# A decoder layer on one core: loops written out, row maxima copied from SBUF to SBUF, and the opening of the delta stage in another order

## The chip, the cores and the metric

The kernel runs on one core of one Trainium2 chip. The metric is the device time of one execution in microseconds, the median over several runs. Three runs of the kernel before gave 4286.59, 4286.80 and 4287.48 us.

## What is computed

The reference is one decoder layer on x of 8 x 256 x 512 (float32), cut here to what matters:

```
x = x + delta_attention(layernorm(x))          # 16 key heads, 2 value heads each, sequences of 512 steps
        # qkv, z = projections; causal convolution of 4 taps; k normalized
        # per step: delta = (v - k.S) * beta ; S = S * decay + k (x) delta ; o = q.S
        # out = rmsnorm(o) * silu(z) @ W_out.T
x = x + cross_attention(layernorm(x), ctx, mask)   # 16 heads of 16 channels, 8 batches
        # q, k, v projections, softmax(mask * q.k / 4 - (1 - mask) * 1e6) * mask, times v
x = x + ffn(layernorm(x))                      # silu(x W1.T) * (x W3.T), Walsh-Hadamard of 2048, W2
```

All products are made in float32 precision, most of them as three products of rounded parts (`w_hi` and `w_lo`, `xh` and `xl`).

## The kernel before

The program is written by hand for each engine: every instruction stands in the order in which its engine runs it, and events (semaphores, class `Event`) tell when data is there. A wait counts up to round times events per round. Where the round is a loop's variable, the count is computed in registers of the engine; where it is a number of the program text, it is a constant.

**Delta stage (`delta_net`).** The outer loop runs over 16 heads (`HK`), the inner one over 4 sections (`NSEC`) of 512 token columns. A section s does its own recurrence as a blocked triangular inverse in 6 levels (`lv`, LEVELS = 7), while it already makes the projections, convolutions, norms and scans of section s+1 and the output product of section s-1. `run` (L1006 to L1021) writes heads 0 and 15 out and puts heads 1 to 14 into a hardware loop (`Fori`) on PE, DVE and ACT; SP and GpSimd (POOL) are written out for all heads. A section on PE begins with the transposes of the values (`pe_values`, L439). Each engine has a prologue for the first section: SP loads the first four of eight weight pieces (`w_raw`, L1028) and then the rows of decays. ACT rounds a weight piece (`act_weights`, L740), DVE makes the rest of it (`dve_weights`, L745), and PE projects (`pe_project`, L406) as soon as a piece is split. ACT takes each product out (`act_conv`, L612 and L615), DVE runs the three other taps (`dve_conv`, L811), the guard and the normed keys (L823, L827), four scans of the decays (`dve_decays`, L835) and the tables (`dve_a`, L843). In the prologue DVE first waits for `pads` (cleared borders, POOL L1061 to L1063) and `ones_set` (12 copies that preset the buffers `x_l`, POOL L1066).

**Cross attention (`cross_attention`).** The work is cut into 16 units (u): a batch and half of its heads (f = 0 or 1). A unit has 32 steps (n). At each step PE makes a product of scores for the output (`pe_scores`, L1384) and, 30 steps ahead, one for the maxima (`pe_pass1`, L1360); DVE takes the maximum of each row (L1614), ACT the exponential (L1546). The maximum is not subtracted by an engine: its negative, rounded (`mxh`) plus rest (`mxl`), is put into rows 126 and 127 of the stacked queries `q_stack`, where the keys hold ones, so that the score product subtracts it. Every 8 steps a group g (0 to 3) of 8 x 128 maxima is turned by PE (L1372), rounded by ACT (`act_max`, L1493) and split by DVE (L1618). ACT then sends the two parts to DRAM (`act_max_out`, L1504, two DMAs), waits until they have landed there, and fetches them into the two rows (`act_max_in`, L1510, one DMA). Scores of step 0 wait for groups 0 and 1, those of step 16 for groups 2 and 3. SP loads the stacked queries and keys for coming units (`stack`, L1247, `stack_masks`, L1255): eight 128 KB DMAs and two small ones for each half (e = 0, 1) of a unit. The weights of the third stage are prepared on the side. `batches` (L1193) puts units 2 to 13 into a hardware loop of two units on PE, ACT and DVE.

**Feed-forward (`feed_forward`).** PE is written out; ACT, DVE and SP have hardware loops.

## Time and profile before

| what | us |
|---|---|
| median of the three runs | 4286.80 |
| the profiled execution, as timed | 4285.89 |
| its span | 4284.1 |
| PE busy | 3929.7 |
| DVE busy | 2938.0 |
| ACT busy | 2431.1 |
| POOL busy | 630.9 |

The span is what the profiler saw between the first and the last instruction. Times in the rows below count from its start. PE is the matmul side of TensorE and PEld its weight load; SPq and ACTq are DMAs issued by SyncE and ScalarE. "Idle before" is the time in which an engine had nothing to run, put down to what ended it; "issue" means that the profile shows nothing that was waited for.

### The profile page before, as it was taken

What the parts mean: (1) busy time and instruction counts of PE and PEld (TensorE: products, weight loads), DVE (VectorE), ACT (ScalarE), POOL (GpSimd) and SP (SyncE); (2) the same over time, 40 slices, a digit from 0 to 9 for tenths busy, and PEclk for the clock granted to TensorE, in tenths of its full rate; (3) what the DMA queues carried; (4) which work ended last, traced back from release to release, by engine and by line L of the source; (5) the groups of instructions that cost most, each with busy time, mean ns of one, the idle gap of its engine ahead of it and who ended that gap; (6) DMA issues with size and microseconds to landing.
All of it is one profiled execution on the core that took longest, in us unless ns stands there. A gap on an engine that the chain in (4) does not pass through costs nothing. (4 is left out here: it accounts for less than half of the span.)

```text
span 4284.1 us, 75444 instructions
## 1 busy us (share of the span) xinstructions
PE 3929.7 (92%) x26288; PEld 2918.3 (68%) x26288; DVE 2938.0 (69%) x5022; ACT 2431.1 (57%) x4813; POOL 630.9 (15%) x585
## 2 busy tenths in 40 slices
PE   3899999999999999999999999995798989699998
PEld 2677777777777777777777777773444444488886
DVE  3788888887887878888888888884555555422222
ACT  2677677776676767767677767762345454411111
POOL 0000000000000000000000000002346554400110
PEclk8999999999999999999999999997899999899999
DMA  2010111010100101011010110002656665210001
GB/s 77 16 43 26 34 36 34 26 39 20 38 31 26 43 17 44 26 34 36 16 44 26 34 36 33 27 16 58 106 99 108 105 113 90 81 43 10 20 15 40
DMA packets 156748, 188.82 MB, mean 44 GB/s; under 512 B 13340, under 2 KB 97052, under 8 KB 156348
## 3 DMA queue, kind: packets, MB, share of 16 engines
q1 hardware_dynamic: 153916, 182.62, 18.1%
q8 instruction: 229, 3.75, 0.4%
q10 hardware_dynamic: 2432, 1.05, 0.2%
q14 instruction: 171, 1.40, 0.1%
HBM read 151.31 MB, written 30.15 MB: 42 GB/s over the span
## 5 line engine op out<-in xcount | busy, mean ns | idle before, releaser
L406 PE MATMUL pj<-xh,w_hi 128*128 128x512 f32 x1536 | 684.1, 445 | 16.8 <-DVE w_lo L745 16.5
L406 PE MATMUL pj<-xh,w_lo 128*128 128x512 f32 x1536 | 607.4, 395 | 0.0
L406 PE MATMUL pj<-xl,w_hi 128*128 128x512 f32 x1536 | 601.0, 391 | 0.0
L1056 POOL TENSOR_TENSOR silu_z<-silu_z,exp_z 128x512 f32<-128x512 f32 x128 | 185.2, 1468 | 2643.6 <-ACT exp_z L632 2643.6
L1614 DVE TENSOR_REDUCE row_max<-s 128x1 f32<-128x512 f32 x512 | 340.8, 686 | 281.6 <-PE s L1360 278.4
L1546 ACT ACTIVATE probs<-s 128x512 f32<-128x512 f32 x512 | 293.1, 595 | 325.2 <-PE s L1384 321.1
L406 PEld LDWEIGHTS pj<-xh,w_hi 128*128 128x128 f32 x1536 | 291.0, 189 | 65.6 <-DVE w_lo L745 17.0
L406 PEld LDWEIGHTS pj<-xh,w_lo 128*128 128x128 f32 x1536 | 288.7, 188 | 66.0
L406 PEld LDWEIGHTS pj<-xl,w_hi 128*128 128x128 f32 x1536 | 292.2, 190 | 50.1 <-issue 14.8
L1384 PE MATMUL s<-q_stack,k_stack 128*128 128x512 f32 x512 | 251.9, 494 | 72.6 <-DMA q_stack<-row_maxima 68.3
L811 DVE SCALAR_TENSOR_TENSOR conv_v<-conv_in,conv_w_section,conv_v 128x512 f32<-128x512 f32 x384 | 287.8, 750 | 10.7 <-ACT conv_v L615 1.6
L612 ACT ACTIVATE conv_in<-pj 128x512 f32<-128x512 f32 x256 | 153.8, 601 | 209.6 <-PE pj L406 95.0
L686 ACT ACTIVATE t_and_u<-tp 128x512 f16<-128x512 f32 x320 | 190.9, 597 | 121.4 <-PE tp L499 120.5
L835 DVE TENSOR_TENSOR_SCAN decays<-decays,beta_diag 128x386 f32<-128x386 f32 x256 | 243.7, 953 | 0.0
L1360 PE MATMUL s<-k_stack,q_stack 126*128 126x512 f32 x512 | 228.6, 449 | 16.0 <-DMA k_stack<-mask_stack 9.2
L623 ACT ACTIVATE exp_z<-pj 128x512 f32<-128x512 f32 x128 | 76.4, 597 | 276.7 <-PE pj L406 276.7
L462 PE MATMUL pj<-wo_hi,u_final 128*128 128x512 f32 x512 | 224.1, 438 | 5.4 <-ACT u_final L661 5.2
L891 DVE TENSOR_TENSOR x_all<-x_all,pj 128x512 f32<-128x512 f32 x256 | 174.0, 684 | 79.2 <-PE pj L462 78.2
L1384 PEld LDWEIGHTS s<-q_stack,k_stack 128*128 128x128 f32 x512 | 98.4, 193 | 181.9 <-ACT probs L1546 90.6
L462 PE MATMUL pj<-wo_lo,u_final 128*128 128x512 f32 x512 | 202.3, 395 | 0.0
L899 DVE TENSOR_TENSOR v_tok<-v_tok,delta_first 128x512 f32<-128x512 f32 x128 | 88.6, 692 | 165.5 <-ACT delta_first L718 151.9
L1920 DVE TENSOR_TENSOR f_silu<-f_lin,f_silu 128x512 f32<-128x512 f32 x64 | 44.1, 689 | 230.2 <-PE f_lin L1851 230.2
(257 smaller groups left out, 9925.5 us busy)
## 6 DMA issues: line engine op xcount, KB each, us to landing
w_raw<-in_w_in SPq DMA_DIRECT2D x128, 256.0 KB, 6.2
decays<-decay_by_head SPq DMA_DIRECT2D x64, 512.0 KB, 3.8
decays<-decay_by_head SPq DMA_DIRECT2D x64, 256.0 KB, 5.1
q_stack<-qk_parts SPq DMA_DIRECT2D x128, 128.0 KB
k_stack<-qk_parts SPq DMA_DIRECT2D x128, 128.0 KB
f_raw<-in_f_w SPq DMA_DIRECT2D x32, 256.0 KB, 2.6
x_all<-in_x SPq DMA_DIRECT2D x4, 1024.0 KB, 9.9
source<-in_ctx SPq DMA_DIRECT2D x8, 512.0 KB
```

What stands on the lines that cost most here:

```text
L406: mm = pe.matmul(pj[j % 2][:, :], a[:, j, k * P:(k + 1) * P], b[:, k, bp * WIN:(bp + 1) * WIN], start=(n == 0), stop=(n == 3 * KT - 1))
L462: mm = pe.matmul(pj[i % 2][:, :], a[p][:, i * P:(i + 1) * P], b[:, p, :], start=(n == 0), stop=(n == 3 * PV - 1))
L612: act.activation(cin[j % 2][:, :, TAPS - 1:], pj[j % 2][:, :].rearrange("p (b t) -> p b t", b=2), ACT.Copy)\
L686: act.activation(half_pair(c, lv), tu_bank[c][:, :].rearrange("p (a n i) -> p a n i", a=2, i=1 << lv), ACT.Copy)\
L811: dve.scalar_tensor_tensor(out=out, in0=cin[j % 2][:, :, tap:tap + SEQ], scalar=conv_t[:, j * TAPS + tap:j * TAPS + tap + 1], in1=out, op0 ...
L835: dve.tensor_tensor_scan(dec[:, i, :], dec[:, i, :], beta_diag[:, i, :], 0.0, ALU.mult, ALU.add).then_inc(E["dec"].sem, 1)
L891: dve.tensor_tensor(y_all[:, 4 * bp + i, :], y_all[:, 4 * bp + i, :], pj[i % 2][:, :], ALU.add).then_inc(E["yadd"].sem, 1)
L1056: pool.tensor_tensor(sz[p][:, :], sz[p][:, :], ez[p][:, :], ALU.mult).then_inc(E["sz"].sem, 1)
L1360: pe.matmul(s1[n % 2][:, :], qs[f][0:R_MAX, h, tt * P:(tt + 1) * P], ks[f][0:R_MAX, h, :], start=True, stop=True).then_inc(E["s1"].sem, 1)
L1384: pe.matmul(s2[n % 2][:, :], ks[f][:, h, st * P:(st + 1) * P], qs[f][:, h, :], start=True, stop=True).then_inc(E["s2"].sem, 1)
L1546: act.activation(pt[:, n % RP, :], s2[n % 2][:, :], ACT.Exp).then_inc(E["ex"].sem, 1)
L1614: dve.reduce_max(mx[g % 2][:, i:i + 1], s1[n % 2][:, :], AX_X).then_inc(E["rm"].sem, 1)
```

## The change

Three things are changed. (1) The hardware loops of the delta stage, of cross attention and of the feed-forward stage are written out in the program text, so that the loop's branch and the registers for counts are gone. (2) `act_max_out` and `act_max_in` are replaced by `act_max_rows`: four DMAs of 4 x 128 numbers, each from `mxh` or `mxl` straight into one of the two rows for one head. They are issued where the DMAs to DRAM stood, and the rounding of a group waits for the four DMAs of the group before it. (3) The prologue of the delta stage is put in another order on PE, ACT and DVE; the wait for `ones_set` moves to the first section, and so does `dve_weights` of pieces 4 to 7, to level 3.

```diff
@@ -585,9 +585,10 @@
         def pe_prologue(pe):
             first = Section(0, 0)
             for j in range(GATE):
+                if j == VALUE + 1:
+                    pe_norms(pe, first)
                 for half in range(2):
                     pe_project(pe, first, 0, j, 0, None, half)
-            pe_norms(pe, first)
             E["kss"].wait(pe, first, 0)
             for i in range(4):
                 pe_kq(pe, first, i)
@@ -766,17 +767,19 @@
 
         def act_prologue(act):
             first = Section(0, 0)
+            for j in range(RING):
+                act_weights(act, 0, j)
             act.wait_ge(pads, 5)
             for q in range(NM):
                 act_beta(act, first, q)
-            for j in range(RING):
-                act_weights(act, 0, j)
-            for j in range(GATE):
-                act_conv(act, first, j)
+            act_conv(act, first, KEY)
+            act_conv(act, first, QUERY)
+            act_square(act, first, None)
+            act_conv(act, first, VALUE)
+            act_norms(act, first)
+            act_conv(act, first, VALUE + 1)
             for j in range(RING, PIECES):
                 act_weights(act, 0, j)
-            act_square(act, first, None)
-            act_norms(act, first)
 
         def act_epilogue(act, s, hk):
             act_out_squares(act, s)
@@ -914,7 +917,12 @@
             if nxt:
                 dve_conv_weights(dve, t, nhk)
                 dve_beta(dve, t, nbp, nhk)
+            if not prev:
+                dve.wait_ge(ones_set, 2 * (LEVELS - 1))
             for lv in range(1, LEVELS):
+                if lv == 3 and not prev:
+                    for j in range(RING, PIECES):
+                        dve_weights(dve, 0, j)
                 if lv in (5, 6) and prev:
                     dve_y(dve, s + -1, prev[1], 2 * lv - 9)
                 for c in range(2 if lv < WIDE else 0):
@@ -977,20 +985,19 @@
 
         def dve_prologue(dve):
             first = Section(0, 0)
-            dve.wait_ge(pads, 4)
-            dve.wait_ge(ones_set, 2 * (LEVELS - 1))
+            dve_beta(dve, first, 0, 0)
             dve_conv_weights(dve, first, 0)
-            dve_beta(dve, first, 0, 0)
             for j in range(RING):
                 dve_weights(dve, 0, j)
-            for j in range(GATE):
-                dve_conv(dve, first, j)
-            for j in range(RING, PIECES):
-                dve_weights(dve, 0, j)
-            dve_norm_guard(dve, first)
-            dve_normed(dve, first)
+            dve.wait_ge(pads, 4)
             for q in range(NM):
                 dve_decays(dve, first, q)
+            dve_conv(dve, first, KEY)
+            dve_conv(dve, first, QUERY)
+            dve_norm_guard(dve, first)
+            dve_conv(dve, first, VALUE)
+            dve_normed(dve, first)
+            dve_conv(dve, first, VALUE + 1)
             for b in range(2):
                 for c in range(2):
                     dve_a(dve, first, b, c)
@@ -1012,10 +1019,8 @@
                     section(eng, Section(hk, bp), bp, hk, prev, nxt, first, not last)
 
             prologue(eng)
-            head(0, True, False)
-            with eng.Fori(1, HK - 1) as hk:
-                head(hk, False, False)
-            head(HK - 1, False, True)
+            for hk in range(HK):
+                head(hk, hk == 0, hk == HK - 1)
             epilogue(eng, Section(HK - 1, NSEC - 1), HK - 1)
 
         def load_weights(sp, hk, pieces):
@@ -1173,7 +1178,6 @@
         h_buf = [m.sb(f"had_buf{i}", [P, FC * HC]) for i in range(2)]
         h_hi, h_lo = (m.sb(n, [P, FC * HC], F32R) for n in ("had_hi", "had_lo"))
         parts_d = nc.dram_tensor("qk_parts", [2, 2, 2, P, HID], F32).ap()
-        max_d = nc.dram_tensor("row_maxima", [2, 2, 8, P], F32).ap()
         s2 = [m.ps(f"s2_{i}") for i in range(2)]
         s1 = [m.ps(f"s1_{i}") for i in range(2)]
         av = [m.ps(f"av{e}") for e in range(2)]
@@ -1181,7 +1185,7 @@
...
-            s1=STEPS, rm=STEPS, mt=4, mxh=4, mxl=4, mr0=32, mr1=32, mw=128, sw=64, s2=STEPS, ex=STEPS,
+            s1=STEPS, rm=STEPS, mt=4, mxh=4, mxl=4, mr0=128, mr1=128, sw=64, s2=STEPS, ex=STEPS,
@@ -1193,13 +1197,8 @@
         def batches(eng, start, unit):
 
             start(eng)
-            for f in range(2):
-                unit(eng, f, 0, f, True, True)
-            with eng.Fori(1, BATCH - 1) as b:
-                for f in range(2):
-                    unit(eng, b * 2 + f, b, f, True, True)
-            for f in range(2):
-                unit(eng, (BATCH - 1) * 2 + f, BATCH - 1, f, f == 0, False)
+            for u in range(UNITS):
+                unit(eng, u, u // 2, u % 2, u < UNITS - 1, u < UNITS - 2)
 
         @block.sync
         def _(sp):
@@ -1374,8 +1373,8 @@
         def pe_scores(pe, u, f, n):
 
             if n % 16 == 0:
-                E["mr0"].wait(pe, u, n + 15)
-                E["mr1"].wait(pe, u, n + 15)
+                E["mr0"].wait(pe, u, 4 * n + 63)
+                E["mr1"].wait(pe, u, 4 * n + 63)
             if n >= 2:
                 E["ex"].wait(pe, u, n - 2)
             else:
@@ -1487,28 +1486,20 @@
         def act_max(act, u, g):
             E["mt"].wait(act, u, g)
             if g == 0:
-                E["mw"].wait_before(act, u)
+                E["mr1"].wait_before(act, u)
             else:
-                E["mw"].wait(act, u, 32 * g - 1)
+                E[f"mr{1 - g % 2}"].wait(act, u, 64 * (g // 2 if g % 2 == 0 else g // 2 + 1) - 1)
             act.activation(mxh[:, :], turn[0:8, 0:P], ACT.Copy, scale=-1.0).then_inc(E["mxh"].sem, 1)
 
-        def act_max_out(act, u, g):
+        def act_max_rows(act, u, f, g):
 
             E["mxh"].wait(act, u, g)
             E["mxl"].wait(act, u, g)
-            if g >= 2:
-                E[f"mr{g % 2}"].wait(act, u, 15)
-            else:
-                E[f"mr{g % 2}"].wait_before(act, u)
+            h0 = 4 * (g % 2) + g // 2
             for i, part in enumerate((mxh, mxl)):
-                act.dma_start(max_d[g % 2, i], part[:, :].bitcast(F32)).then_inc(E["mw"].sem, 16)
-
-        def act_max_in(act, u, f, g):
-
-            E["mw"].wait(act, u, 32 * g + 31)
-            h0 = 4 * (g % 2) + g // 2
-            act.dma_start(qs[f][R_MAX:R_MAX + 2, h0:h0 + 3:2, :].bitcast(F32),
-                          max_d[g % 2].rearrange("o (h q) t -> o h (q t)", h=2)).then_inc(E[f"mr{g % 2}"].sem, 16)
+                for j in range(2):
+                    act.dma_start(qs[f][R_MAX + i:R_MAX + i + 1, h0 + 2 * j, :].bitcast(F32).rearrange("r (q t) -> r q t", t=P),
+                                  part[4 * j:4 * j + 4, :].bitcast(F32)).then_inc(E[f"mr{g % 2}"].sem, 16)
 
         def act_out(act, u, e):
             E["av"].wait(act, u, 4 * e + 3)
@@ -1528,9 +1519,7 @@
                     act_part(act, u, i)
             for g in range(3):
                 act_max(act, 0, g)
-                act_max_out(act, 0, g)
-                if g < 2:
-                    act_max_in(act, 0, 0, g)
+                act_max_rows(act, 0, 0, g)
 
         def act_unit(act, u, b, f, has1, has2):
             for n in range(STEPS):
@@ -1548,20 +1537,14 @@
                     act_down_weights(act, u)
                 if n in (11, 14) and has2:
                     act_part(act, u + 2, n // 14)
-                if n == 4:
-                    act_max_in(act, u, f, 2)
-                elif n == 3:
+                if n == 3:
                     act_max(act, u, 3)
                 elif n == 5:
-                    act_max_out(act, u, 3)
-                elif n == 12:
-                    act_max_in(act, u, f, 3)
+                    act_max_rows(act, u, f, 3)
                 elif n in (11, 19, 27) and has1:
                     act_max(act, u + 1, n // 8 - 1)
                 elif n in (13, 21, 29) and has1:
-                    act_max_out(act, u + 1, n // 8 - 1)
-                elif n in (20, 28) and has1:
-                    act_max_in(act, u + 1, 1 - f, n // 8 - 2)
+                    act_max_rows(act, u + 1, 1 - f, n // 8 - 1)
             if not has1:
                 act_out(act, u, 1)
 
@@ -1818,7 +1801,7 @@
             load(0, True)
             for g in range(2, GROUPS):
                 load_down(sp, g)
-            with sp.Fori(1, GROUPS) as g:
+            for g in range(1, GROUPS):
                 load(g, False)
 
         @block.gpsimd
@@ -1901,8 +1884,7 @@
                         E["down"].wait_before(act, r)
                     act.activation(h_hi[c % 2][:, :], hid[:, :], ACT.Copy).then_inc(E["hhi"].sem, 1)
 
-            slices(0)
-            with act.Fori(1, GROUPS * NW) as r:
+            for r in range(GROUPS * NW):
                 slices(r)
 
         @block.vector
@@ -1926,8 +1908,7 @@
                     for t in range(4):
                         dve.tensor_tensor(x_all[:, 4 * w + t, :], x_all[:, 4 * w + t, :], acc[t][:, :], ALU.add)\
                            .then_inc(E["out"].sem, 1)
-            group(0)
-            with dve.Fori(1, GROUPS) as g:
+            for g in range(GROUPS):
                 group(g)
 
 
```

How the order moves, at three places.

DVE, the opening of the delta stage, before (`w_lo`, `wo_lo` are the rests of weight pieces, `rnorm` the guard, `decays` the scans, `a_t` the tables):

```order
L798 TENSOR_SCALAR conv_w_section<-conv_w 128x16
L792 TENSOR_SCALAR beta_section<-beta 128x8
L745 TENSOR_TENSOR w_lo<-w_raw,w_hi 128x512 x4
L811 SCALAR_TENSOR_TENSOR conv_k<-conv_in,conv_w_section,conv_k 128x512 x3
L811 SCALAR_TENSOR_TENSOR conv_q<-conv_in,conv_w_section,conv_q 128x512 x3
L811 SCALAR_TENSOR_TENSOR conv_v<-conv_in,conv_w_section,conv_v 128x512 x6
L745 TENSOR_TENSOR w_lo<-w_raw,w_hi 128x512 x2
L745 TENSOR_TENSOR wo_lo<-w_raw,wo_hi 128x512 x2
L823 TENSOR_SCALAR rnorm<-ms 128x512
L827 TENSOR_TENSOR k_normed<-conv_k,rnorm 128x512
L835 SCALAR_TENSOR_TENSOR decays<-decays,beta_diag 128x386 x4
```

and of the change:

```order
L795 TENSOR_SCALAR beta_section<-beta 128x8
L801 TENSOR_SCALAR conv_w_section<-conv_w 128x16
L746 TENSOR_TENSOR w_lo<-w_raw,w_hi 128x512 x4
L838 SCALAR_TENSOR_TENSOR decays<-decays,beta_diag 128x386 x4
L814 SCALAR_TENSOR_TENSOR conv_k<-conv_in,conv_w_section,conv_k 128x512 x3
L814 SCALAR_TENSOR_TENSOR conv_q<-conv_in,conv_w_section,conv_q 128x512 x3
L826 TENSOR_SCALAR rnorm<-ms 128x512
L814 SCALAR_TENSOR_TENSOR conv_v<-conv_in,conv_w_section,conv_v 128x512 x3
L830 TENSOR_TENSOR k_normed<-conv_k,rnorm 128x512
L814 SCALAR_TENSOR_TENSOR conv_v<-conv_in,conv_w_section,conv_v 128x512 x3
```

The scans went ahead of the convolutions, guard and normed keys in between them, and the four later weight pieces are gone from here.

ACT, cross attention, steps 3 to 8 of unit 0 (`probs` are the exponentials), before:

```order
L1493 ACTIVATE neg_max_hi<-turn 8x128 [waits x_mw,x_mt]
L1546 ACTIVATE probs<-s_0 128x512 [waits x_s2]
L1510 DMA q_stack<-row_maxima 2x2x512 [waits x_mw]
L1546 ACTIVATE probs<-s_1 128x512 [waits x_s2]
L1504 DMA row_maxima<-neg_max_hi 8x128 [waits x_mr1,x_mxl,x_mxh]
L1504 DMA row_maxima<-neg_max_lo 8x128
```

and of the change:

```order
L1492 ACTIVATE neg_max_hi<-turn 8x128 [waits x_mr0,x_mt]
L1535 ACTIVATE probs<-s_0 128x512 [waits x_s2]
L1535 ACTIVATE probs<-s_1 128x512 [waits x_s2]
L1501 DMA q_stack<-neg_max_hi 1x4x128 [waits x_mxl,x_mxh]
L1501 DMA q_stack<-neg_max_hi 1x4x128
L1501 DMA q_stack<-neg_max_lo 1x4x128 x2
```

Three DMAs at two places became four at one, and the rounding waits on `x_mr0` (rows landed in `q_stack`) instead of `x_mw` (parts landed in DRAM).

PE, from the last products of section 3 of head 0 to the first of head 1; before, with the loop's entry:

```order
L579 MATMUL xp<-b_t,v_tok 128x256
L581 MATMUL xp<-b_t,v_tok 128x128
L1016 UNCONDITIONAL_BRANCH
L1016 ISA
L59 REGISTER_ALU
L439 MATMUL pj<-consts,conv_v 128x128 x8
```

and of the change:

```order
L579 MATMUL xp<-b_t,v_tok 128x256
L581 MATMUL xp<-b_t,v_tok 128x128
L439 MATMUL pj<-consts,conv_v 128x128 x8
L447 MATMUL tp<-square,ones 128x512
```

The matmuls are the same; branch and register instructions are gone.

## Rows read from the trace of the kernel before

**Rows 1.** Windows of four stages: busy of each engine, granted clock, DMA share, GB/s

```profile
85.10:124.90 39.80, 18.84 (x67) 14.55 (x68) 20.65 (x32) 14.45 (x28) 8.19 (x17) 0.70 0.23 73
295.40:2751.60 2456.20, 2370.80 (x18259) 1850.75 (x18258) 2032.57 (x3474) 1725.44 (x3472) 161.72 (x113) 1.00 0.10 32
3023.00:3655.30 632.30, 566.06 (x2690) 299.11 (x2691) 371.56 (x632) 312.56 (x612) 328.28 (x334) 0.94 0.58 101
3733.00:4284.10 551.10, 535.10 (x2304) 434.21 (x2304) 131.90 (x192) 78.73 (x128) 60.57 (x61) 0.99 0.10 30
```

**Rows 2.** Timeline of PE, where sections of the delta stage begin: start, length

```profile
209.50 1.04 PE L439 MATMUL pj<-consts,conv_v 128*128 128x128 f32 x8
...
252.88 1.04 PE L439 MATMUL pj<-consts,conv_v 128*128 128x128 f32 x8
...
295.43 1.04 PE L439 MATMUL pj<-consts,conv_v 128*128 128x128 f32 x8
...
2751.58 1.04 PE L439 MATMUL pj<-consts,conv_v 128*128 128x128 f32 x8
...
2794.54 1.04 PE L439 MATMUL pj<-consts,conv_v 128*128 128x128 f32 x8
...
2838.52 1.04 PE L439 MATMUL pj<-consts,conv_v 128*128 128x128 f32 x8
```

**Rows 3.** Waits from 296 to 2751 us: total, times, longest

```profile
DVE i_minus_a L866 <- issue: 30.4, 13, 2.5
...
PE pj L439 <- issue: 12.8, 13, 1.4
```

**Rows 4.** Timelines and DMA issues, the opening of the delta stage and its first section

```profile
w_raw<-in_w_in SPq DMA_DIRECT2D x8, 256.0 KB, 3.4
...
86.62 6.72 POOL L1066 COPY x_l<-ident 128x512 f16<-128x512 f16 x12
93.45 0.17 DVE L798 TENSOR_SCALAR conv_w_section<-conv_w 128x16 f32<-128x16 f32 x1 [16.08 <-POOL x_l L1066]
...
96.15 2.17 ACT L740 ACTIVATE w_hi<-w_raw 128x512 fp32r<-128x512 f32 x4
...
97.54 0.79 PE L406 MATMUL pj<-xh,w_hi 128*128 128x512 f32 x1 [16.52 <-DVE w_lo L745]
...
119.63 3.51 DVE L835 TENSOR_TENSOR_SCAN decays<-decays,beta_diag 128x386 f32<-128x386 f32 x4
...
124.86 1.04 PE L439 MATMUL pj<-consts,conv_v 128*128 128x128 f32 x8
...
137.24 0.76 DVE L925 TENSOR_TENSOR x_l<-xp,half_mask 128x256 f16<-128x256 f32 x2 [0.18 <-PE xp L483]
```

**Rows 5.** Waits of the whole execution, PE for row maxima

```profile
PE s L1384 <- DMA q_stack<-row_maxima: 68.3, 15, 8.9
```

**Rows 6.** Timeline of PE and windows, cross attention at the start of units 2 and 3

```profile
3107.00 0.76 PE L1384 MATMUL s<-q_stack,k_stack 128*128 128x512 f32 x1 [5.55 <-DMA q_stack<-row_maxima]
...
3148.84 0.47 PE L1384 MATMUL s<-q_stack,k_stack 128*128 128x512 f32 x1 [2.64 <-DMA q_stack<-row_maxima]
...
3107.00:3113.50 6.50, 6.50 (x27) 3.99 (x28) 1.38 (x2) 1.19 (x2) 0.00 (x0) 0.56 0.96 110
...
3148.80:3154.30 5.50, 5.46 (x27) 3.62 (x28) 1.29 (x2) 1.08 (x2) 2.25 (x2) 0.69 0.54 151
```

**Rows 7.** Timeline of the queues of SP and ACT, end of unit 1; then the start phase

```profile
3095.06 0.64 SPq L1255 DMA_DIRECT2D k_stack<-mask_stack  x1
...
3098.90 0.60 ACTq L1510 DMA_DIRECT2D q_stack<-row_maxima  x1
...
3099.70 0.27 ACTq L1504 DMA_DIRECT2D row_maxima<-neg_max_hi  x1
...
3012.26 0.27 ACT L1493 ACTIVATE neg_max_hi<-turn 8x128 fp32r<-8x128 f32 x1 [10.62 <-DMA row_maxima<-neg_max_lo]
```

**Rows 8.** DMA queues, 3023 to 3107 us, units 0 and 1, written out already

```profile
q8 instruction: 3, 0.05, 0.3%
q14 instruction: 3, 0.02, 0.1%
```

## The prediction

> **What bounds the kernel now.** I read four views. First the windows by stage [rows 1]: the heads 1 to 14 of the delta stage take 2456 us at a granted clock of 1.00 with PE busy 97% of it, cross attention from its first score takes 632 us with PE busy 90% and a clock of 0.94, and the feed-forward stage 551 us with PE busy 97%. PE is therefore the bound nearly everywhere, and an edit is worth what it takes out of PE's idle time or gives back of its clock. Then the timeline of PE at the section starts [rows 2] and the waits within heads 1 to 14 [rows 3], which show what a loop costs. Then the opening of the delta stage [rows 4], where PE stands idle for 16.5 us. Last the waits and the queues of cross attention [rows 5 to 7], where PE waits 68.3 us in 15 places for the row maxima. The profiled execution took 4285.89 us, 0.9 less than the median of the runs; I sum against it and add 0.9 at the end.
>
> **Loops of the delta stage: 36 us.** Sections 2 and 3 of head 0 and sections 0 and 1 of head 15 are written out already and do the same work as their fellows in the loop. By their starts [rows 2] they take 43.38 (252.88 less 209.50), 42.55 (295.43 less 252.88), 42.96 (2794.54 less 2751.58) and 43.98 us (2838.52 less 2794.54), 172.87 together. Heads 1 to 14 run from 295.43 to 2751.58, 175.44 each. The difference, 2.57, times 14 is 36.0 us. The waits tell where it lies: at 13 passes from the loop's end to its beginning DVE stood 30.4 us, 2.3 each, and PE 12.8 us in front of its first transposes, for nothing the profile can name [rows 3]. The 30.4 is the lower bound of this term, 38 the upper, if the register instructions cost a little inside the sections too. The register instructions by themselves I put at nothing: PE is at 97% and its sequencer runs ahead; if that cover were gone, they could only add to the gain. SP and POOL were written out before.
>
> **Loops elsewhere: 0.** In the feed-forward stage PE, written out before and after, is busy 535.1 of 551.1 us [rows 1], and ACT and DVE are busy 79 and 132 us of it, so what their loops cost lies beside PE. In cross attention the loop's passes lie in PE's wait for row maxima.
>
> **Opening of the delta stage: 14 us.** DVE waits until 93.45 for the 12 presets of POOL (86.62 to 93.34), then ACT writes eight diagonals and only at 96.15 rounds the first weight piece, and PE begins at 97.54 [rows 4]. The weights were there much earlier: issued at 85.15, a weight DMA of this stretch lands in 3.4 us [rows 4], so at 88.5. In the new order ACT rounds the first piece at once (2.17 us for four, 0.54 each), DVE needs about 0.65 for its rest, and PE begins at 89.8, 7.7 us earlier. From PE's first product to the first transposes (124.86) it is 27.3 us now. In that stretch the scans (3.51 us) and the weight pieces 4 to 7 on DVE (four of 0.65) stand between convolutions and tables; in the new order the scans run while PE makes its first product, and guard and normed keys sit between convolutions. That takes off 3.5 + 2.6 + about 1.6 for ACT's round trip, 7.7 us more: the transposes begin at about 109.5. What is given back: the weight pieces now stand in section 0 ahead of `x_l` of level 3, which has an idle of only 0.18 us in front of it [rows 4]. So up to 2.4 of the 2.6 us reach it; six projection products of PE (some 1.4 us) lie between its sending and its use, which leaves 1 to 2.4. 15.4 less 1.5 is 14. Bounds: 11, if DMA and diagonals come later than reckoned, and 16. The presets themselves are off the path: done at 93.34, wanted in section 0.
>
> **Row maxima: 76 us.** The wait at score step 0 ends with the fetch of group 1. It is issued at 3098.90 and ends PE's wait at 3107.00, 8.1 us later [rows 6, 7], behind SP's stack transfers (DMA share 0.96 [rows 6]). In the new order the direct DMAs of group 1 leave at step 21, where the DMAs to DRAM left; those had landed by 3098.90, as the fetch waits for them. PE would reach step 0 at about 3101.7. So this wait goes, all 15 times: 68.3 us [rows 5].
> The clock comes with it. After the wait of 5.55 us PE works 6.5 us at 0.56 of full clock, after 2.64 us 5.5 us at 0.69 [rows 6]; the same work at full clock is 6.5 x 0.56 = 3.6 and 5.5 x 0.69 = 3.8 us. Even units gain 2.9, odd ones 1.7, times seven each is 32. I take 28, as the weight loads and the waits for ACT don't shrink with it; bounds 0 (the clock falls all the same) and 32.
> Then what is late next: rounding of group 3 at step 3 now waits until the four DMAs of group 2, issued at step 29 (3099.70 [rows 7]), are in `q_stack`. ACT reaches that point near 3107.2; the last of the four goes out near 3100.4, and with the 8.1 us of the fetch it lands at 3108.5. Behind it on ACT stand all exponentials of the unit, and PE waits for those. That is 1.3 us in the seven even units, 9 us together; odd units have less traffic (wait 2.64 instead of 5.55). In the start phase one rounding waits 10.62 us for a DMA of the group before [rows 7]; group 2, sent there, lands when the fetch of group 1 lands now, so ACT stops at step 3 of unit 0 for about 6 us. Issue: two DMAs of 0.27 us and a fetch of 0.60 become four, which nothing before shows in this shape. At 0.27 each, near the two whose source they share, they take 1.1 us in one place where ACT has 0.6 to 1.2 us of room; I count 0.3 us of delay per unit, 5 us. At 0.60 each, the fetch's price, it would be rival C.
> 68.3 + 28 - 9 - 6 - 5 = 76. Bounds 30 (rival B) and 97 (no stall at all). The next stack transfer is the cover that could give way: its last DMA goes out at 3095.06 [rows 7], with 8.1 us it lands at 3103.2, and PE wants it at step 2, near 3105. It holds by 2 us.
>
> **Sum.** 36 + 14 + 76 = 126. 4285.9 - 126 = 4159.9, plus 0.9: **4161 us**.
>
> **Rivals.**
> A, the forecast.
> B, the wait moves to ACT. Four DMAs need longer through the crowded engines than two, say 2 us more, and every rounding that waits for landed rows stops ACT: even units 3.3 us, odd 1, 30 us in all, the start 6; and the clock still falls (28 lost). Cross attention then gives 68.3 - 30 - 6 = 32, the total is 82: 4205 us. For it: fetch latency of 8.1 us and 10.62 us for one DMA [rows 7]. Against: three rows of DMAs in each group go, and the late group is wanted only at step 16.
> The Trainium skill, DMA: Bandwidth & Descriptors, section "Queues, rings and completion order", says that a DMA engine takes a packet from each queue with work in turn. By it every one of ACT's four DMAs may have to wait a packet of SP's, which speaks for this rival.
> C, issue costs 0.60 us each. 4 x 0.60 = 2.4 against the 0.55 of the pair before; 0.9 of the excess uncovered in each of 60 groups is 54 us: 4161 + 54 = 4215.
> D, the loops of the delta stage give nothing, since written-out code pays at its own block ends what the loop paid in one place: 4161 + 36 = 4197. Against it are the four written-out sections in rows 2.
> E, slower. In cross attention the written-out code must be fetched while the DMA engines are full. Units 0 and 1 fetch 3 + 3 blocks of instructions [rows 8]; for the 12 units of the loop that would be 36 fetches. If an engine has run dry at each and the fetch takes the 8.1 us of a small DMA there, it costs 292 us: 4453. It decides from 16 such stops on (126 / 8.1). Against: units 0 and 1 are written out, fetch those six blocks, and PE's idle in them is the same wait for row maxima as in the loop. The Trainium skill, Runtime: NRT & Kernel Launch, section "Instruction fetch mechanics", has the next block fetched while the present one runs, so by it no engine would run dry here.
>
> **Chances.** A 0.60, B 0.20, C 0.07, D 0.06, E 0.04, no change that can be told 0.03 (a measurement of this kernel tells 0.2%, 8.6 us, from none). Low end: 36 + 2, 16 and 97 give 151, 4136; with 6 us for small waits of ACT and DVE that vanish with the registers, 4130. High end 4212, which takes in B and D; C and E are outside. Faster 0.93, same 0.03, slower 0.04.
>
> **What would show it.** Heads 1 to 14 at 172.9 us each, no "issue" idle in front of the first transposes: the loops. PE's first product near 90 and the first transposes near 109: the opening. No wait of PE for `q_stack` DMAs at step 0, units of about 37 us instead of 42.7, a granted clock near 1.0 through cross attention, ACT's rounding waiting 1 us in even units: the row maxima. Direct DMAs of 0.6 us in ACT's queue would show C, roundings that wait over 3 us B. The forecast is wrong if the units stay over 40 us or if heads 1 to 14 stay at 175.

## The result, and the profile after

The changed kernel took **4265.61 us** (median, 4258.96 to 4268.49), the kernel before beside it 4286.59 (4284.69 to 4287.48). The ratio is 0.9955, with a 95% interval of 0.9943 to 0.9967: 21 us faster, where 126 were forecast. The profiled execution took 4265.61 us as well, with a span of 4263.8.

Windows by stage of the kernel after: start and end, length, busy time of PE, PEld, DVE, ACT and POOL, granted clock, DMA share, GB/s. They answer to [rows 1]: opening, heads 1 to 14, cross attention from the first score to the start of unit 15, where the third window of before ends too. The last two belong to one place in cross attention, taken up below. (A share counts each packet in the stretch in which it starts, so it can exceed 1.)

```profile
85.10:110.98 25.88, 18.05 (x66) 13.82 (x67) 21.25 (x28) 14.79 (x28) 11.36 (x17) 0.80 0.33 112
282.70:2703.80 2421.10, 2363.15 (x18258) 1850.56 (x18257) 2045.69 (x3474) 1719.69 (x3472) 168.20 (x113) 1.00 0.10 32
2968.90:3632.30 663.40, 574.22 (x2692) 293.17 (x2690) 376.51 (x633) 306.87 (x612) 326.33 (x334) 0.93 0.58 98
3141.60:3149.00 7.40, 5.78 (x29) 2.40 (x29) 4.35 (x7) 3.31 (x7) 2.90 (x3) 1.00 1.06 118
3154.30:3157.70 3.40, 3.40 (x15) 1.56 (x15) 1.05 (x2) 0.61 (x2) 0.00 (x0) 0.50 1.08 122
```

The opening went from 39.8 to 25.9 us and the heads from 2456.2 to 2421.1, as forecast. Units 0 to 14 of cross attention grew from 632.3 to 663.4 us where some 556 were forecast (632.3 less 76): PE is busy 574.2 of it and idle 89.2 (before 566.1 and 66.2).

Timeline of PE and of the other engines in the opening and at the section starts, kernel after (answers to [rows 2, 4]):

```profile
87.21 9.89 POOL L1071 COPY x_l<-ident 128x512 f16<-128x512 f16 x12
88.47 1.26 ACT L741 ACTIVATE w_hi<-w_raw 128x512 fp32r<-128x512 f32 x2 [1.45 <-DMA w_raw<-in_w_in]
90.08 0.79 PE L406 MATMUL pj<-xh,w_hi 128*128 128x512 f32 x1 [8.47 <-DVE w_lo L746]
94.35 4.41 DVE L838 TENSOR_TENSOR_SCAN decays<-decays,beta_diag 128x386 f32<-128x386 f32 x4 [1.28 <-DMA decays<-decay_by_head]
...
110.98 1.04 PE L439 MATMUL pj<-consts,conv_v 128*128 128x128 f32 x8
154.21 1.04 PE L439 MATMUL pj<-consts,conv_v 128*128 128x128 f32 x8
...
282.71 1.04 PE L439 MATMUL pj<-consts,conv_v 128*128 128x128 f32 x8
...
2703.84 1.04 PE L439 MATMUL pj<-consts,conv_v 128*128 128x128 f32 x8
```

The first weight piece is rounded at 88.47 (forecast 88.5), PE begins at 90.08 (89.8), and the first transposes come at 110.98 instead of 124.86 (109.5). Heads 1 to 14 take 2703.84 less 282.71, that is 172.94 each (172.9). At the start of head 15 the kernel is 2751.58 less 2703.84 = 47.7 us ahead. All that is lost is lost behind it. Section 1 of head 0 began at 166.95 in the kernel before:

```profile
166.95 1.04 PE L439 MATMUL pj<-consts,conv_v 128*128 128x128 f32 x8
```

Waits of the kernel after, 2960 to 3665 us: total, times, longest.

```profile
PEld s L1383 <- ACT probs L1535: 152.0, 213, 6.4
PE s L1383 <- ACT probs L1535: 78.9, 75, 5.5
ACT neg_max_hi L1492 <- DMA q_stack<-neg_max_lo: 56.8, 16, 12.2
PEld s L1383 <- DMA q_stack<-neg_max_lo: 54.7, 30, 2.8
DVE neg_max_lo L1601 <- ACT neg_max_hi L1492: 39.9, 17, 6.0
ACT probs L1535 <- issue: 24.8, 13, 1.9
PE s L1383 <- DMA q_stack<-neg_max_lo: 7.0, 3, 2.3
```

PE's wait of 68.3 us for row maxima [rows 5] is down to 7.0. In its place ACT waits 56.8 us in 16 places before it rounds, for rows of the group before to land, and PE waits for ACT's exponentials. Two of the 16 are long, one ahead of the first score and one at step 3 of unit 0:

```profile
2967.05 0.27 ACT L1492 ACTIVATE neg_max_hi<-turn 8x128 fp32r<-8x128 f32 x1 [12.17 <-DMA q_stack<-neg_max_lo]
...
2982.52 0.27 ACT L1492 ACTIVATE neg_max_hi<-turn 8x128 fp32r<-8x128 f32 x1 [7.29 <-DMA q_stack<-neg_max_lo]
```

The other 14 stand at step 27 of a unit and last 1.3 to 4.1 us, 37.3 together. Before, the same rounding waited 14.7 us for parts to land in DRAM, 10.6 of them ahead of the first score.

The 54.7 us (PEld) and 7.0 us (PE) that the profile puts down to `q_stack<-neg_max_lo` are not spent on rows. The program's order shows it. The scores of step 0 need groups 0 and 1. They also wait for the exponentials of step 31, which ACT makes after it has rounded group 2 at step 27, and it may round group 2 only when group 1 has landed. Groups 2 and 3 have landed in the same way before step 16.

The form of the direct DMAs: duration in ns (smallest, median, largest), first and last start, for each of the two parts.

```profile
L1501 ACTq DMA_DIRECT2D q_stack<-neg_max_hi x124: 580/580/613, 2967.7 to 3639.3; - x124
L1501 ACTq DMA_DIRECT2D q_stack<-neg_max_lo x124: 580/580/649, 2968.9 to 3640.5; - x124
```

Each holds ACT's queue 0.58 us, not the 0.27 of [rows 7]. Both effects meet at steps 27 to 31 of a unit. Timeline of ACT and its queue, end of unit 3:

```profile
3137.68 0.25 ACT L1492 ACTIVATE neg_max_hi<-turn 8x128 fp32r<-8x128 f32 x1
...
3139.20 1.21 ACTq L1501 DMA_DIRECT2D q_stack<-neg_max_hi  x2
3140.44 1.19 ACTq L1501 DMA_DIRECT2D q_stack<-neg_max_lo  x2
3141.67 1.78 ACT L1535 ACTIVATE probs<-s 128x512 f32<-128x512 f32 x3 [2.31 <-PE s L1383]
...
3148.96 0.27 ACT L1492 ACTIVATE neg_max_hi<-turn 8x128 fp32r<-8x128 f32 x1 [2.85 <-DMA q_stack<-neg_max_lo]
3149.13 1.05 ACT L1535 ACTIVATE probs<-s 128x512 f32<-128x512 f32 x2
3149.62 1.19 ACTq L1501 DMA_DIRECT2D q_stack<-neg_max_hi  x2
3150.84 1.19 ACTq L1501 DMA_DIRECT2D q_stack<-neg_max_lo  x2
3152.08 1.08 ACT L1535 ACTIVATE probs<-s 128x512 f32<-128x512 f32 x2 [1.90 <-issue]
```

and of PE in the same place:

```profile
3149.76 0.50 PE L1383 MATMUL s<-q_stack,k_stack 128*128 128x512 f32 x1 [1.66 <-ACT probs L1535]
...
3153.31 0.47 PE L1383 MATMUL s<-q_stack,k_stack 128*128 128x512 f32 x1 [2.35 <-ACT probs L1535]
```

The four DMAs of group 1 are issued by 3141.6. ACT comes to the rounding of group 2 (step 27) at 3146.1 and stands there 2.85 us, until 3148.96: the rows land about 7.3 us after the last was issued, at a DMA share of 1.06 (fourth window above), beside the last of SP's stack transfers and the transfers that follow them. Then four DMAs in a row hold ACT's sequencer from 3149.62 to 3152.03, and exponentials that PE wants come behind them. PE stands 1.66 and 2.35 us. Behind it the granted clock is 0.50, the lower of its two levels, from 3154.3 to 3157.7 (last window above). The prediction put such waits into step 3 of the even units and none at step 27; beyond unit 0 none came at step 3.

### The profile page after: what moved, and what is told of

It reads as the page before. It is cut to its first block and busy times, and to the rows that moved or that the text cites. A ratio compares the mean times of both kernels' runs of the same rounds, so it can differ in the third digit from the quotient of the medians.

```text
span 4263.8 us, 69187 instructions
## 1 busy us (share of the span) xinstructions
PE 3933.2 (92%) x26288; PEld 2913.2 (68%) x26288; DVE 2957.9 (69%) x5022; ACT 2419.9 (57%) x4813; POOL 638.7 (15%) x585
```

## The experiments

All were timed in 3 rounds against the kernel before, which took 4284.3, 4283.1 and 4282.3 us in the three sets. Each starts from the changed kernel unless its text says otherwise. "A group" is the row maxima of two heads. Two causes are at stake. *Issue* is the time for which ACT's sequencer is held by the DMAs that it starts. *Landing* is the time until their rows are in `q_stack`, for which the next rounding waits. The diffs are cut to the lines that carry the edit; "..." marks lines left out within them.

**e1_dram_rows: the changed kernel with the way through DRAM put back.**

```diff
                 elif n in (13, 21, 29) and has1:
-                    act_max_rows(act, u + 1, 1 - f, n // 8 - 1)
+                    act_max_out(act, u + 1, n // 8 - 1)
+                elif n in (20, 28) and has1:
+                    act_max_in(act, u + 1, 1 - f, n // 8 - 2)
```

> The changed kernel with the way of the row maxima through DRAM put back, loops written out and opening reordered as changed. Both theories of the loss in cross attention (issue of the direct DMAs, waits for their landing) say that the 48 us won before cross attention come through in full: 4286.6 - 48 = 4238 us, with PE's wait for row maxima back at about 68 us. If instead the written-out loop of cross attention costs the time, this kernel keeps that cost and stays near 4266 us.

Measured 4234.48 us (4233.68 to 4237.56), ratio 0.9884 (0.9867 to 0.9900): 31 us under the whole change. Its waits name what the change had taken away (total, times, longest):

```profile
PE s L1384 <- DMA q_stack<-row_maxima: 69.1, 15, 9.3
```

So the direct rows take this wait away and still cost 31. Everything else in the change is worth 50 (43 to 57 by the interval).

**e2_two_buffers: `mxh` and `mxl` doubled.** The tiles and their uses by index are left out of the cut. Rounding of a group waits for the landing of the group before last.

```diff
-            if g == 0:
-                E["mr1"].wait_before(act, u)
+            if g < 2:
+                E[f"mr{g}"].wait_before(act, u)
             else:
-                E[f"mr{1 - g % 2}"].wait(act, u, 64 * (g // 2 if g % 2 == 0 else g // 2 + 1) - 1)
-            act.activation(mxh[:, :], turn[0:8, 0:P], ACT.Copy, scale=-1.0).then_inc(E["mxh"].sem, 1)
+                E[f"mr{g % 2}"].wait(act, u, 63)
+            act.activation(mxh[g % 2][:, :], turn[0:8, 0:P], ACT.Copy, scale=-1.0).then_inc(E["mxh"].sem, 1)
```

> The changed kernel with two buffers each for the parts of the maxima, so that the rounding of a group waits for the rows of the group before last, not of the last. Landing theory: the waits of the rounding (56.8 us in all, 2 to 3 at step 27 of each unit) vanish, and with them the gap of 3.4 us between steps 29 and 30 falls to 1.7: 30 us from that, 5 from unit 0, and up to 28 if the clock no longer falls: 4203 to 4231 us. Issue theory: ACT stands as long in its four DMAs as before, the waits only lie beside that; the time falls by less than 10 us, to 4256 or above, and the gap of 3.0 us from step 31 to step 0 stays.

Measured 4211.08 us (4210.51 to 4212.50), ratio 0.9829 (0.9813 to 0.9846). No rounding waits for landed rows any more, and from the scores of step 29 to those of step 30 it is 1.7 us in every unit, where the changed kernel had about 3.4 in most. The wait is worth 54.5 us here, in the range of the landing theory and far from that of the issue theory.

**e3_two_dmas: one buffer, but two DMAs of 8x128 for a group instead of four of 4x128.** The stacks hold the four even heads first, so that the two heads of a group are neighbours. For it SP's stack transfers write another place in SBUF, and PE takes the heads in that order. SP's queue moves the same in units 0 to 14: 35928 packets in the changed kernel and 35969 here, which take 56.8% of 663.4 us and 66.5% of 578.0, that is 377 and 384 us of the engines.

```diff
-                for j in range(2):
-                    act.dma_start(qs[f][R_MAX + i:R_MAX + i + 1, h0 + 2 * j, :].bitcast(F32).rearrange("r (q t) -> r q t", t=P),
-                                  part[4 * j:4 * j + 4, :].bitcast(F32)).then_inc(E[f"mr{g % 2}"].sem, 16)
+                act.dma_start(qs[f][R_MAX + i:R_MAX + i + 1, 2 * g:2 * g + 2, :].bitcast(F32).rearrange("r h (q t) -> r (h q) t", t=P),
+                              part[:, :].bitcast(F32)).then_inc(E[f"mr{g % 2}"].sem, 16)
```

> The changed kernel with the heads of a unit stored even ones first, so that the two heads of a group lie side by side and two DMAs of 8 x 128 numbers do the work of four of 4 x 128; one buffer as in the changed kernel. Issue theory: with 8 source partitions a DMA costs 0.27 us as the ones to DRAM did, a group 0.55 instead of 2.4 us, and the gaps at steps 15, 23 and 31 (0.7, 1.1 and 2.4 us over their old length) go: 4.2 us in 15 units is 63, so 4203 us. If the price belongs to the single target row, each costs 0.58, a group 1.2 us, and half of it goes, 4235. Landing theory: the waits stay as they are; no more than 15 us, 4250 or above.

Measured 4179.75 us (4177.36 to 4182.04), ratio 0.9758 (0.9742 to 0.9775), a larger gain (85.9 us) than any of its three cases. The form of its DMAs:

```profile
L1499 ACTq DMA_DIRECT2D q_stack<-neg_max_hi x62: 627/627/660, 2969.0 to 3552.9; - x62
L1499 ACTq DMA_DIRECT2D q_stack<-neg_max_lo x62: 627/627/1894, 2969.6 to 3553.6; - x62
```

and the line of its waits that was 56.8 us in the changed kernel:

```profile
ACT neg_max_hi L1492 <- DMA q_stack<-neg_max_lo: 40.6, 16, 10.9
```

A DMA of eight source rows costs 0.63 us, one of four 0.58: the price does not go by the source's rows. The rounding still waits, and ends sooner since half as many DMAs have to be issued and to land. Each DMA costs about what the case of 4235 us took, but that case had no shorter rounding waits in it. How much of the gain is the shorter issue and how much the earlier landing can't be told from this run.

**e4_both: e2 and e3 together.**

> Two buffers and two DMAs per group together. If the two costs are the whole loss, cross attention comes to what I had forecast for the change: 48 + 76 us and the stalls of 15 us less, 4286.6 - 139 = 4148 us, clock near 1.0 through the units. If something else takes their place (the next stack transfer at step 2, the clock), it stays above 4190 us and the waits name it.

Measured 4153.70 us (4152.01 to 4156.51), ratio 0.9698 (0.9682 to 0.9714): 131 us under the kernel before beside it, 111.9 under the changed kernel's median, and so faster than both. Windows of units 0 to 14, of e1, e2, e3 and e4 in that order, columns as above:

```profile
2978.30:3608.20 629.90, 563.21 (x2691) 296.81 (x2691) 372.45 (x632) 312.88 (x612) 326.93 (x334) 0.94 0.58 102
```

```profile
2968.50:3579.00 610.50, 551.80 (x2690) 283.31 (x2691) 373.37 (x632) 306.84 (x612) 327.26 (x334) 0.98 0.64 106
```

```profile
2970.10:3548.10 578.00, 542.04 (x2692) 285.63 (x2690) 373.61 (x633) 310.13 (x612) 326.88 (x334) 0.98 0.68 112
```

```profile
2966.50:3523.00 556.50, 536.20 (x2691) 284.31 (x2691) 371.18 (x632) 310.94 (x612) 327.95 (x334) 1.00 0.70 117
```

The work of PE is the same in all (about 2690 matmuls), so differences of its busy time are put down to the clock here: in these units it stands at the lower level for 92 us in the changed kernel, for 20 each in e2 and e3, and not at all in e4. The rest is idle: 574 and 89 us in the changed kernel, 552 and 59 in e2, 542 and 36 in e3, 536 and 20 in e4. Of the 107 us between the changed kernel and e4, 38 are clock and 69 idle time. The two costs are not a sum: going from four DMAs to two gives 85.9 us with one buffer and 57.4 with two; the second buffer gives 54.5 with four DMAs and 26.0 with two. Together they cost 28.5 us more than one by one (111.9 less 57.4 and 26.0).

With two buffers no rounding waits, so the step from e2 to e4 is the price of the issue. It lies where the DMAs are issued. Scores of steps 23 and 24 in unit 7, first of e2, then of e4:

```profile
3286.22 0.40 PE L1383 MATMUL s<-q_stack,k_stack 128*128 128x512 f32 x1
...
3287.92 0.50 PE L1383 MATMUL s<-q_stack,k_stack 128*128 128x512 f32 x1 [1.07 <-ACT probs L1535]
```

```profile
3256.97 0.40 PE L1383 MATMUL s<-q_stack,k_stack 128*128 128x512 f32 x1
...
3257.59 0.50 PE L1383 MATMUL s<-q_stack,k_stack 128*128 128x512 f32 x1
```

In the median of the units the distance from step 23 to 24 goes from 1.70 to 0.61 us, from 15 to 16 from 1.57 to 0.92, from 31 to 0 from 2.59 to 1.47, and from 7 to 8 from 1.11 to 0.91. That is 3.06 us a unit and 46 of the 54 us by which the windows differ. It leaves little to the other order of the heads.

**e5_rows_only, e6_opening_only, e7_delta_loops_only: the kernel before with one part of the change each.** e5 has only the direct rows, all loops kept: as in the change, `act_max_out` and `act_max_in` become `act_max_rows`.

```diff
-                    act_max_out(act, u + 1, n // 8 - 1)
-                elif n in (20, 28) and has1:
-                    act_max_in(act, u + 1, 1 - f, n // 8 - 2)
+                    act_max_rows(act, u + 1, 1 - f, n // 8 - 1)
```

e6 has only the new order of the opening, as in the change; of DVE:

```diff
             for j in range(RING):
                 dve_weights(dve, 0, j)
-            for j in range(GATE):
-                dve_conv(dve, first, j)
...
+            dve.wait_ge(pads, 4)
             for q in range(NM):
                 dve_decays(dve, first, q)
+            dve_conv(dve, first, KEY)
+            dve_conv(dve, first, QUERY)
```

e7 writes out the heads of the delta stage and nothing else:

```diff
             prologue(eng)
-            head(0, True, False)
-            with eng.Fori(1, HK - 1) as hk:
-                head(hk, False, False)
-            head(HK - 1, False, True)
+            for hk in range(HK):
+                head(hk, hk == 0, hk == HK - 1)
```

> The kernel before with the direct DMAs of the row maxima alone, all loops and the opening as before. Issue and landing theory: this part alone makes the kernel slower, by what separates the changed kernel from the one with the way through DRAM put back, 4265.6 - 4234.5 = 31 us, so 4286.6 + 31 = 4318 us. If the loss needed the written-out loop of cross attention, the time is at or under 4286.6.

> The kernel before with the new order of the opening of the delta stage alone. PE's first transposes move from 124.9 to 111 us, section 0 takes 1.1 us longer, so 12.8 us less: 4273.8 us. A rival: part of the 13 us is lost again in later sections or in the clock, 4280.

> The kernel before with heads 1 to 14 of the delta stage written out, nothing else. By the sections: 175.44 down to 172.93 us a head, 14 times 2.5 = 35 us less: 4251.6 us. If the loops of cross attention had a price too, this one and the opening alone would add up to less than the 52 us that the kernel with the way through DRAM has won; if not, 35 + 13 = 48 of them.

Measured: e5 4312.07 us (4310.37 to 4313.90), ratio 1.0065 (1.0049 to 1.0082); e6 4272.08 (4267.91 to 4272.94), 0.9971 (0.9958 to 0.9983); e7 4249.73 (4245.93 to 4254.13), 0.9919 (0.9903 to 0.9936). The product of the three ratios is 0.9954, the ratio of the whole change 0.9955: the parts add up, and the loops that were written out in cross attention and feed-forward give nothing that can be told. With the four intervals taken together this holds within 0.3%. The feed-forward stage takes 551.2 us from its first product to the end, where it took 550.9. The direct rows by themselves are a loss with the loops kept too, and in e5 the rounding waits 55.4 us in 15 places.

**e8_spread: e4 with the second DMA of a group one step later.** In e4 a gap of 1.5 us stays between the scores of step 31 and of the next unit's step 0.

```diff
-                elif n in (13, 21, 29) and has1:
-                    act_max_rows(act, u + 1, 1 - f, n // 8 - 1)
+                elif n in (13, 21, 29, 14, 22, 30) and has1:
+                    act_max_rows(act, u + 1, 1 - f, n // 8 - 1, (1 - n % 2,))
```

> The kernel with two buffers and two DMAs per group, with the second of the two DMAs sent one step later. Issue theory: two issues of 0.63 us in a row hold ACT from step 29 to 30 and leave a gap of 1.5 us at step 31; apart they lie beside an exponential of 0.6 each, and the gap falls to about 0.9: 0.6 in 15 units, 9 us less than 4153.7, so 4145. If that gap is not made by the issue but by something else (landing, the row maxima of DVE), nothing changes: 4152 to 4156.

Measured 4153.74 us (4151.46 to 4155.30), the time of e4, and the gap is still 1.4 us. Two DMAs in a row are not what makes it.

**e9_step_zero: e4, where a unit's first two steps wait for the two last steps of the unit before one by one.** The first pass waits for its row maxima in the same finer way; that product stands two steps earlier, and the gap in question is that of the scores.

```diff
             if n >= 2:
                 E["ex"].wait(pe, u, n - 2)
-            else:
-                E["ex"].wait_before(pe, u)
...
+            elif not is_first(u):
+                E["ex"].wait(pe, u - 1, STEPS - 2 + n)
```

> e4_both (two DMAs per group, two buffers), and at step 0 of a unit PE waits for the exponentials (and at its first-pass step 0 for the row maxima) of step 30 of the unit before, whose buffer it takes, and no longer for those of step 31. e8_spread has shown that the gap of 1.5 us between the scores of step 31 and step 0 isn't made by the two DMAs in ACT's queue. Theory now: it is this wait, which asks for one exponential more than the buffer needs. At step 0 of the unit that begins at 3228.26 the exponentials of steps 30 and 31 end at about 3227.6 and 3228.1; so the gap falls from 1.5 to about 0.9, in 15 units 8 us, half of it given back where ACT paces the next steps: 4146, with 4142 to 4150. Rival, as the waits of the trace put it (PE's weight load at step 0 behind the landing of neg_max_lo): the gap stays at 1.5 and the time at 4152 to 4156.

Measured 4148.87 us (4146.95 to 4150.20), ratio 0.9690 (0.9674 to 0.9706). Timelines of PE at a start of a unit, first of e4, then of e9:

```profile
3226.79 0.40 PE L1383 MATMUL s<-q_stack,k_stack 128*128 128x512 f32 x1
...
3228.26 0.47 PE L1383 MATMUL s<-q_stack,k_stack 128*128 128x512 f32 x1 [0.83 <-ACT probs L1533]
```

```profile
3188.13 0.39 PE L1383 MATMUL s<-q_stack,k_stack 128*128 128x512 f32 x1
...
3189.13 0.47 PE L1383 MATMUL s<-q_stack,k_stack 128*128 128x512 f32 x1 [0.38 <-ACT probs L1533]
```

The gap falls from 1.5 to 1.0 us, in every unit, and the windows of units 0 to 14 from 556.5 to 551.3, by 5 us, which is also what the medians show (4.8). So e4's step 0 waited for one exponential more than its buffer needed. It is the fastest version of the study, 3.1% under the kernel before, though its ratio and that of e4 have intervals that overlap: its gain over e4 rests on the trace.

## Why the prediction was wrong

The forecast was 4161 us with a range from 4130 to 4212; 4265.61 is outside. Its sign was right, and so were two of the three terms. The step that failed is the row maxima.

**Loops of the delta stage, 36 us (30 to 38): held.** 175.44 less 172.94 is 2.50 us a head, 35.0 in fourteen; alone in e7 it is worth 35 (0.81% of 4284). The waits of DVE and PE for nothing the profile can name at the head of the loop are gone. Rival D falls.

**Opening, 14 us (11 to 16): held, 12.7** (166.95 less 154.21). The transposes come 13.9 us earlier, and section 0 takes 43.2 us (154.21 less 110.98) instead of 42.1 (166.95 less 124.86), so 1.1 are given back where 1.5 were reckoned. What came out otherwise: the scans, now first, wait 1.28 us for the decays' DMA and take 4.41 us instead of 3.51. That is 2.2 us, and DVE runs from the scans to the tables with hardly a gap, so it is the likely cause of the 1.5 us by which the transposes miss 109.5; no run tried it apart. Alone in e6 the opening gives 12.4 (0.29%).

**Loops elsewhere, 0: held** (product of the ratios, within 0.3%). Rival E falls with it: in units 0 to 15 the changed kernel fetches 23 blocks of instructions on one queue and 23 on the other, and e1, which has the same written-out loops, needs 629.9 us for units 0 to 14 where before needed 632.3.

**Row maxima, 76 us (30 to 97): this step failed.** It came out at about 28 us lost (e5, 1.0065), outside even its bounds. Units 1 to 13 take 42.3 to 46.8 us, where the prediction called itself wrong above 40. By its own terms:

- "So this wait goes, all 15 times": PE's wait for the row maxima at step 0 did go, all of it by the program's order.
- "At 0.27 each, near the two whose source they share": the term of 5 us was sized by the wrong row. They cost 0.58 each, so 2.4 us stand together in ACT's queue for each group where 0.59 stood. The near price was the fetch, whose target is `q_stack` as well (0.60 in [rows 7]); it had been kept for rival C, at a chance of 0.07. With two buffers, so without a wait in the rounding, halving the number of DMAs is worth 57.4 us (e2 to e4), against 54 for all of rival C's excess and 5 in the sum. For 60 groups it is 0.96 us a group, and the queue is held 1.2 us less in each (2.4 less 1.25).
- "Then what is late next: rounding of group 3 at step 3": the rounding before it was left out. With one buffer every rounding waits for the group before it, and that of group 2 at step 27 asks for DMAs issued at step 21, in the crowd of SP's transfers. The forecast took from the old kernel that group 1's DMAs had landed by 3098.90, but there they numbered two, and wrote to DRAM. Ahead of the first score ACT waits 12.2 us, near the 10.6 of before. At step 3 of unit 0 it waits 7.3, where the sum had 6. At step 27 it waits 37.3 us in 14 units, where the sum had nothing, and the 9 us at step 3 of the even units did not come. The second buffer takes these waits away, and the time falls by 54.5 us.
- "The clock comes with it": it did not come with the change, since PE still stands at steps 29 to 0. It came in e2 to e4: the mean granted clock of the changed kernel and of these is 0.93, 0.98, 0.98 and 1.00, and PE's busy time in e4 is 30 us under that of before (566.1 less 536.2), where 28 were counted. In e4 the direct rows are worth 80.8 us (against e1), near the 76. The change as written could not reach it.
- The start: unit 0 takes 50.3 us (3019.22 less 2968.88), 11 more than before; the rounding of its group 3 waits 7.3 of them. The first score comes 7.5 us sooner after the first product of pass 1, which had not been reckoned.

Rivals B and C had these two mechanisms, at 44 and 54 us. They were treated as alternatives with chances of their own, 0.20 and 0.07. Nothing in either excludes the other, and both mechanisms came true, B's at another step than it named. Their sum, 4161 + 44 + 54 = 4259, is seven short of the measured time, but that is luck in part: from e4 (4153.7) one buffer costs 26.0, four DMAs cost 57.4, and the two together 28.5 more. The range took in B alone, left C just outside at 4215, and never reached the two. The sign of the row maxima alone was wrong too: no case had them below nothing.

The prediction named the Trainium skill, DMA: Bandwidth & Descriptors, section "Queues, rings and completion order", as speaking for B: an engine takes packets from its queues in turn. No run here shows the turns; what the trace shows is that DMAs of 2 KB of rows take some 7 us to land beside transfers that keep the engines busy (share 1.06). It also named the Trainium skill, Runtime: NRT & Kernel Launch, section "Instruction fetch mechanics", against E, and e1 shows no cost of code fetched in cross attention. The Trainium skill, DMA: Bandwidth & Descriptors, section "Issuing engines are not separate DMA queues", calls the time in which a sequencer initiates a DMA usually small relative to the DMA. The trace agrees, 0.58 against some 7 us, and yet it was what cost most (57 to 86 us against 26 to 54 for the wait), since ACT's exponentials stood behind it.

## What to carry to other kernels

- Price the issue of a DMA on an engine that also computes by the row whose **target** is like it, and count it in a block: four of 0.58 us ahead of work that another engine waits for at every step are a real cost, even if the transfer itself is off the path.
- When a hop through memory is cut, ask of each source buffer how long it is now held. A write to DRAM freed it early; a direct write holds it until the crowded engines have delivered. A second 8x128 buffer was worth 26 to 54 us.
- Rivals that don't exclude each other need their sum as a case of its own, and a range that reaches to it.

## What the runs showed of the hardware

- A DMA from ACT whose target is one row of SBUF holds ACT's queue 0.58 us with 4 source rows of 512 B and 0.63 us with 8; the 8x128 source written to DRAM as 8 rows took 0.27 and 0.32. The size of the source does not set it. Whether the number of target rows or the rearranged target does was not tried apart.
- Idle gaps of PE were paid twice here, as idle time and as a lower clock behind them. Of 107 us between the changed kernel and e4 in 15 units, 38 are busy time, with a mean granted clock of 0.93 and 1.00. The clock came back as the gaps at the unit's end closed: from the scores of step 29 to those of step 30 it is 3.4 us in most units of the changed kernel and 1.7 in e4, from step 31 to step 0 it is 3.0 and 1.5.
- A wait put down to a DMA need not be the one that counts. In the changed kernel the program's order rules it out (see above). In e4 the profile puts 22.4 us of PE's weight load, in 30 places, down to `q_stack<-neg_max_lo`; e8, which moved these DMAs, changed no time, and e9, which left them alone and asked for one exponential less, did.
- The scans of the opening took 4.41 us for four where they took 3.51 before, beside POOL's presets (9.89 us instead of 6.72). Both are longer while they run together; the cause was not tried.
